# Three pieces of a state-space scan moved from VectorE to ScalarE and GpSimd

## The edit

Three pieces leave VectorE's list. Of the eight pairs of states of a step, pair 4 is weighed in two moves: ScalarE reads the sums from PSUM and multiplies them by C (`scale_states`), and GpSimd multiplies the result by phi (`weigh_states`). The sum over states is copied from PSUM by ScalarE into a tile `stage` (`copy_y`), and GpSimd adds that to y. The product of dt and x is GpSimd's. Semaphores are counted anew for it. The matrix `pick` is replaced by a slice of the identity, so that its memory is free for `stage`.

```diff
@@ -102,6 +102,7 @@
 NT = len(TERMS) * DE
 DBC = B * R + 2 * B * N
 PR, ZR, LEAD = 4, 3, 2
+ACT_PAIR = 4
...
+        stage = sb("n_stage", [EM, TILES * ROWS])
...
+        by_dve = lambda pairs: pairs - (pairs + 7 - ACT_PAIR) // 8
...
-                if i >= 3:
-                    pe.wait_ge(w_done, i - 2)
+                if i >= 3 and (i - 3) % 8 == ACT_PAIR:
+                    pe.wait_ge(scaled, (i - 3) // 8 + 1)
+                elif i >= 3:
+                    pe.wait_ge(w_done, by_dve(i - 2))
...
-                    pe.wait_ge(y_added, ci)
+                    pe.wait_ge(y_copied, ci)
...
+                    act.wait_ge(w_done, 7 * (j - PR + 1))
+                    act.wait_ge(weighed, j - PR + 1)
...
+            def scale_states(j):
+                i = 8 * j + ACT_PAIR
+                act.wait_ge(tri_mm, i + 1)
+                for h in range(2):
+                    n = 2 * ACT_PAIR + h
+                    col = j % B * 2 * N + N + n
+                    ins = nc.scalar.activation(xs[0:ROWS + 1, j % B, n * E:(n + 1) * E],
+                                               ps_s[0:ROWS + 1, i % 3, h * E:(h + 1) * E], ACT.Copy,
+                                               scale=bc[0:ROWS + 1, group_of(j) % 2, chunk_of(j) % GCH, col:col + 1])
+                ins.then_inc(scaled, 1)
+            def copy_y(ci):
+                act.wait_ge(y_mm, ci + 1)
+                if ci:
+                    act.wait_ge(y_added, ci)
+                nc.scalar.activation(stage[:, :], ps_y[:, 0:TILES * ROWS], ACT.Copy).then_inc(y_copied, 1)
             for s_ in range(FROM, UNTIL):
                 j = s_ + 2
                 if real(j):
@@ -577,11 +601,17 @@
                     guard_log(j, 0)
                     decay(j, 4)
                     guard_log(j, 1)
+                    if real(s_):
+                        scale_states(s_)
                     decay(j, 5)
                     gain(j, 0)
                     guard_log(j, 2)
                     gain(j, 1)
                     gain(j, 2)
+                elif real(s_):
+                    scale_states(s_)
+                if s_ % 2 == 0 and real(s_ - 2):
+                    copy_y((s_ - 2) // 2)
...
+            def times_x(g):
+                cols = slice(0, width[g])
+                pool.wait_ge(soft, TILES * (g + 1))
+                if g:
+                    pool.wait_ge(xg_in, 16 * g)
+                if g >= 3:
+                    pool.wait_ge(x_mm, first[g - 2])
+                if width[g] < held[g]:
+                    link(pool, part_step, p_.memset(dtx[:, g % 3, :, width[g]:held[g]], 0.0))
+                xi = xi_of(g)
+                p_.tensor_tensor(dtx[:, g % 3, :, cols], dt[:, :, cols], xi[:, :, ::-1] if g // GPK % 2 else xi,
+                                 ALU.mult).then_inc(dtx_done, 1)
...
+            def weigh_states(j):
+                pool.wait_ge(scaled, j + 1)
+                pair = lambda ap: ap.rearrange("p (n g e) -> p n g e", n=2, e=DE)
+                n = 2 * ACT_PAIR
+                x = pair(xs[0:ROWS, j % B, n * E:(n + 2) * E])
+                state = phi[0:ROWS, j % PR, :].rearrange("p (g n e) -> p n g e", n=N, e=DE)[:, n:n + 2]
+                p_.tensor_tensor(x, x, state, ALU.mult).then_inc(weighed, 1)
             def halve(j, i):
                 if j and i == 0:
                     pool.wait_ge(quad_done, j)
-                pool.wait_ge(w_done, 8 * j + 2 * i + 2)
+                if i == ACT_PAIR // 2:
+                    pool.wait_ge(weighed, j + 1)
+                pool.wait_ge(w_done, by_dve(8 * j + 2 * i + 2))
...
+            def add_y(ci):
+                k, c = ci // NCH, ci % NCH
+                lo, hi = c * ROWS, min((c + 1) * ROWS, L)
+                pool.wait_ge(y_copied, ci + 1)
+                pool.wait_ge(set_up, 4 + TILES)
+                if ci:
+                    pool.wait_ge(y_added, ci)
+                src = stage[:, :].rearrange("p (t l) -> p t l", l=ROWS)
+                if k < 2:
+                    y = s.ysum[:, :, ::-1] if k % 2 else s.ysum[:, :, :]
+                    ins = p_.tensor_tensor(y[:, :, lo:hi], y[:, :, lo:hi], src[:, :, 0:hi - lo], ALU.add)
+                else:
+                    y = s.ysum[:, :, :].rearrange("p t (h w) -> p t w h", w=W)
+                    y = y[:, :, ::-1, ::-1] if k % 2 else y
+                    cuts = sorted({lo, hi, min(-(-lo // H) * H, hi), max(hi // H * H, lo)})
+                    for a, e in zip(cuts, cuts[1:]):
+                        if (e - a) % H == 0 and a % H == 0:
+                            yy = y[:, :, a // H:e // H, :]
+                            pp = src[:, :, a - lo:e - lo].rearrange("p t (w h) -> p t w h", h=H)
+                        else:
+                            yy = y[:, :, a // H, a % H:a % H + e - a]
+                            pp = src[:, :, a - lo:e - lo]
+                        ins = p_.tensor_tensor(yy, yy, pp, ALU.add)
+                ins.then_inc(y_added, 1)
...
+                    weigh_states(s_)
                     halve(s_, 2)
                     add_halves(s_, 0)
                     halve(s_, 3)
                     add_halves(s_, 2)
                     add_quads(s_)
+                if s_ % 2 == 0 and real(s_ - 2):
+                    add_y((s_ - 2) // 2)
+                if (g := due(s_, DT_LEAD)) is not None:
+                    times_x(g)
...
+                if p == ACT_PAIR:
+                    return
...
-                    if g is not None and p == 1:
-                        times_x(g)
...
-                if s_ % 2 == 0 and real(s_ - 2):
-                    add_y((s_ - 2) // 2)
...
```

More of the change, by code:

```diff
@@ L153, in _ @@
             sp.dma_start(s.tri[:, :], d["tri"]).then_inc(scan_in, 16)
-            sp.dma_start(s.pick[:, :], d["pick"]).then_inc(scan_in, 16)
             for t, n in ((0, 1), (1, 5), (2, 2 + NPIECE)):
@@ L160, in _ @@
                 sp.dma_start(s.xi_dram[1, :, SLOT[t], :], s.xi_turned[:, SLOT[t], :]).then_inc(s.turned_stored, 16)
-            sp.wait_ge(scan_in, 48)
+            sp.wait_ge(scan_in, 32)
             sp.wait_ge(xp_in, 16)
@@ L326, in scan @@
             sem("n_y_mm"))
-        soft, phi_done, log_done, g_done = sem("n_soft"), sem("n_phi_done"), sem("n_log_done"), sem("n_g_done")
+        y_copied, soft, phi_done, log_done, g_done = sem("n_y_copied"), sem("n_soft"), sem("n_phi_done"), sem("n_log_done"), sem("n_g_done")
         dbc_copied, dtx_done, cum_step, cum_done, bc_copied, x_done, w_done, y_added, pads = (
@@ L333, in scan @@
             Count(sem("n_half_step")), sem("n_quad_done"))
+        scaled, weighed = sem("n_scaled"), sem("n_weighed")
         xg_in, zc_out, wdt_in = sem("n_xg_in"), sem("n_zc_out"), [sem(f"n_wdt_in{i}") for i in range(2)]
@@ L471, in fill @@
                         mm = nc.tensor.matmul(ps_z[0:ROWS, i % 2, c * 64:(c + 1) * 64],
-                                              dbc[:, c * ROWS:(c + 1) * ROWS], s.pick[:, :], start=True, stop=True)
+                                              dbc[:, c * ROWS:(c + 1) * ROWS], s.ident[0:DBC, B * R:DBC], start=True, stop=True)
                     mm.then_inc(bc_mm, 1)
@@ L547, in decay @@
                 if q == 0 and j >= PR:
-                    act.wait_ge(w_done, 8 * (j - PR + 1))
+                    act.wait_ge(w_done, 7 * (j - PR + 1))
+                    act.wait_ge(weighed, j - PR + 1)
                 if q == 0 and j == 0:
@@ L661, in _ @@
                                            ).then_inc(set_up, 1)
+                if s_ == UNTIL - 1:
+                    pool.wait_ge(y_added, STEPS // 2)
                 if s_ >= 0 and s_ % KSTEPS == 10 and s_ // KSTEPS + 1 < K:
@@ L714, in copy_bc @@
                 if g >= 2:
-                    dve.wait_ge(w_done, 8 * first[g - 1])
+                    dve.wait_ge(w_done, 7 * first[g - 1])
+                    dve.wait_ge(scaled, first[g - 1])
                 v_.tensor_copy(bc[0:ROWS, g % 2, 0:n, :],
@@ L718, in copy_bc @@
                                ).then_inc(bc_copied, 1)
[L720 to L731, removed]
             def running_sum(g, u):
@@ L744, in keep_sums @@
                 v_.tensor_copy(cum_last[:, :], dt[:, :, width[g] - 1]).then_inc(cum_done, 1)
[L746 to L769, removed]
             for s_ in range(FROM, UNTIL):
@@ L789, in _ @@
                     copy_bc(g)
-            dve.wait_ge(y_added, STEPS // 2)
 def gate(nc, d, s):
@@ L1757, in lay_out @@
     d["wdt"], d["xp"] = wdt.reshape(B * R, K, TILES, EM), xpl
-    d["pick"] = np.eye(DBC, dtype=f)[:, B * R:]
     d["tri"] = np.zeros((ROWS + 1, ROWS + 1), f)
@@ L1837, in persist_scan @@
     s.wdt = s.keep(ctx, "wdt", B * R, 2, TILES, EM)
-    s.tri, s.pick = s.keep(ctx, "tri", ROWS + 1, ROWS + 1), s.keep(ctx, "pick", DBC, 2 * B * N)
+    s.tri = s.keep(ctx, "tri", ROWS + 1, ROWS + 1)
     s.a_part, s.eye = s.keep(ctx, "a_part", NT, K * GD * N, dt=BF16), s.keep(ctx, "eye", NT, DE)
```

## What the kernel has to compute

```python
dlt = jax.nn.softplus(dlt)
dA = dlt[..., None] * A_log[None, :, :, None, :]
phi = jnp.exp(-jnp.cumsum(dA, axis=3))
dbx = dlt[..., None] * jnp.swapaxes(b, 2, 3)[:, :, None] * xs[..., None]
h = phi * jnp.cumsum(dbx / (phi + 1e-12), axis=3)
y = jnp.einsum('bkdln,bknl->bkdl', h, c) + Ds[None, :, :, None]
```

## The kernel as it stood

| | |
|---|---|
| Time, median of 3 (range) | 2627.94 us (2624.68 to 2634.76) |
| Profiled execution: its time, its span | 2628.72 us, 2625.9 us |
| VectorE busy | 2181.8 us (83%) |
| TensorE busy | 2157.6 us (82%) |
| ScalarE busy | 1768.9 us (67%) |
| GpSimd busy | 1431.3 us (55%) |
| Granted TensorE clock, mean | 0.916 |

### Profiler output for the unedited kernel

The page is one execution under the profiler, slowest core; times in us unless marked ns, Lnnn a source line. Parts: engine busy times, 40 slices in busy tenths (PEclk is TensorE's granted clock), DMA queues, the critical chain, the costliest instruction groups (busy, mean ns, idle before and its releaser), DMA issues. The chain is left out here.

```text
span 2625.9 us, 31517 instructions
## 1 busy us (share of the span) xinstructions
PE 2157.6 (82%) x8970; PEld 1323.9 (50%) x8970; DVE 2181.8 (83%) x5544; ACT 1768.9 (67%) x2305; POOL 1431.3 (55%) x1215
## 2 busy tenths in 40 slices
PE   6578888888888888888888888888888883689995
PEld 3244544545445445445444545444544441479982
DVE  7489999899999999999999999999995598543336
ACT  2287778777877877787787877877882643423336
POOL 3456676566576657658656765766765274000001
PEclk9689899899999999899999998999999996789996
DMA  2320221122122112212211212212111100102011
GB/s 64 132 58 25 48 50 42 26 54 53 22 54 48 34 35 55 50 23 55 47 35 40 55 30 44 55 28 43 40 24 50 28 0 0 35 1 53 23 44 31
DMA packets 229103, 107.03 MB, mean 41 GB/s; under 512 B 193459, under 2 KB 225003, under 8 KB 227496
## 3 DMA queue, kind: packets, MB, share of 16 engines
q1 hardware_dynamic: 228656, 104.38, 18.3%
q0 software_dynamic: 112, 0.53, 0.1%
q10 hardware_dynamic: 168, 0.12, 0.0%
HBM read 74.76 MB, written 30.21 MB: 40 GB/s over the span
## 5 line engine op out<-in xcount | busy, mean ns | idle before, releaser
L481 PE MATMUL n_ps_s<-s_u,s_tri 123*123 123x384 f32 (+1 forms) x2432 | 1098.7, 540 | 190.1 <-DVE s_u L695 188.4
L624 POOL TENSOR_TENSOR n_half<-s_u 122x384 f32<-122x384 f32 x608 | 617.4, 1022 | 590.8 <-DVE s_u L695 584.5
L695 DVE SCALAR_TENSOR_TENSOR s_u<-s_phi,n_bc,n_ps_s 123x192 f32<-123x192 f32 x2432 | 887.3, 406 | 44.2 <-PE n_ps_s L481 44.0
L685 DVE SCALAR_TENSOR_TENSOR s_u<-s_u,n_bc,n_ps_x 122x192 f32<-122x192 f32 x2432 | 888.5, 406 | 9.4 <-ACT s_u L569 6.6
L552 ACT ACTIVATE s_phi<-n_ps_z 123x512 f32<-123x512 f32 x912 | 527.6, 594 | 346.0 <-PE n_ps_z L451 343.0
L481 PEld LDWEIGHTS n_ps_s<-s_u,s_tri 123*123 123x123 f32 (+1 forms) x2432 | 385.3, 197 | 435.1 <-issue 250.1
L564 ACT ACTIVATE s_u<-s_phi,s_eps 122x1024 f32<-122x1024 f32 x456 | 522.2, 1145 | 0.0
L569 ACT ACTIVATE s_u<-s_u 122x1024 f32<-122x1024 f32 x456 | 465.5, 1057 | 0.0
L451 PEld LDWEIGHTS n_ps_z<-n_ad,n_z 96*123 96x123 bf16 x1824 | 254.1, 149 | 404.0 <-issue 229.9
L451 PE MATMUL n_ps_z<-n_ad,n_z 96*123 96x256 bf16 x1824 | 370.6, 298 | 90.5 <-issue 58.8
L628 POOL TENSOR_TENSOR n_half<-n_half 122x384 f32<-122x384 f32 x304 | 318.9, 1049 | 11.9
(11 more groups left out here) (209 smaller groups left out, 2285.4 us busy)
## 6 DMA issues: line engine op xcount, KB each, us to landing
n_z<-zc_scratch SPq DMA_DIRECT2D x912, 45.8 KB, 2.8
zc_scratch<-n_parts SPq DMA_DIRECT2D x48, 366.0 KB, 2.9
n_xg<-xi_scratch SPq DMA_DIRECT2D x15, 732.0 KB, 5.0
s_tw<-in_tw SPq DMA_DIRECT2D x8, 648.0 KB, 4.8
xi_scratch<-s_phi SPq DMA_DIRECT2D x3, 1152.0 KB, 4.2
xi_scratch<-s_u SPq DMA_DIRECT2D x3, 1152.0 KB, 8.1
p_ti<-in_ti SPq DMA_DIRECT2D x8, 432.0 KB, 3.7
zc_scratch<-n_parts SPq DMA_DIRECT2D x12, 274.5 KB, 2.6
```

The source lines that it names most:

```text
L481: nc.tensor.matmul(ps_s[0:ROWS + 1, i % 3, 0:2 * E], s.tri[0:n, :], xs[0:n, j % B, p * 2 * E:(p + 1) * 2 * E], start=True, stop=True).then ...
L624: p_.tensor_tensor(half[:, i, :], x[:, 0:2 * E], x[:, 2 * E:4 * E], ALU.add).then_inc(halved, 1)
L685: ins = v_.scalar_tensor_tensor(by_gd(xs[0:ROWS, j % B, n * E:(n + 1) * E]), by_state(gs[0:ROWS, j % 2, :], n), scalar(j, ROWS, 0, n), by_ ...
L695: ins = v_.scalar_tensor_tensor(by_gd(xs[0:ROWS + 1, j % B, n * E:(n + 1) * E]), by_state(phi[0:ROWS + 1, j % PR, :], n), scalar(j, ROWS + ...
```

## Forecast, written ahead of the run

The prediction took VectorE, busy 281.2 of 300 us, to pace the scan. A gain of 1.47 us a step less 0.6 us for waiting left 0.85 us, 130 us over 152 steps, so 2500 us, range 2430 to 2585 us.

## Measured

Slower: a run takes 0.62% more time than it did.

The changed kernel takes 2647.48 us (median of 7 runs, 2643.01 to 2653.27) against 2627.94 us: ratio 1.0062, 95% interval 1.0047 to 1.0076. It is slower, by about 0.6%. The interval lies clear of 1, and every run of the changed kernel is slower than the slowest of 7 runs of the kernel before (2636.65 us). Its profiled execution has a span of 2651.4 us.

What follows compares the result with a forecast made beforehand.

Steps and rivals of the forecast that it cites:

- 0.6 us a step for waiting: In the scan: 0.6 us a step allowed for engines waiting on one another, taken off the 1.47 us gain.
- VectorE's running sums waiting for GpSimd's slower product: In the scan: VectorE's running sums wait for dt times x from GpSimd; within the 0.6 us a step.
- late halving: On GpSimd: splits of dt delay halving, holding VectorE's next drive and TensorE's sum over states; within 0.6 us a step.
- the two splits of dt would be late: On GpSimd: two splits, 2.83 us and a cast each, in consecutive steps, make halving late.
- 1.47 us a step as the gain without waits: In the scan: work off VectorE shrinks the 12.36 us step by 1.47 us, 223 us in all.
- 130 us forecast: Whole scan of 152 steps: 0.85 us a step left after waiting, 130 us gained.
- the load of each engine: Per scan step after the change: VectorE 10.9 us, ScalarE 10.5 us, GpSimd some 10.3 us.
- about 0.75 us: ScalarE, per step: two weighings of 192 elements and half a copy of 366 add about 0.75 us.
- The rival with GpSimd at twice the price: GpSimd's strided weighing and turned sums take twice plain time; 12.7 us a step, about 2680 us; slower given 0.08.
- that side of the line: Whole kernel: the changed kernel comes out slower than before, chance 0.08.
- The plain price: On GpSimd: weighing near 1.02 us, product 2.83 us, y's sum about 1 us every second step.

## Looking back

### Why the prediction was wrong

- **The main cause.** The change made the kernel slower because GpSimd's added work sits ahead of its second split of dt, and SyncE, whose list held the store of that split ahead of the next load of z, could not start the load. TensorE's wait for z rose from 46.9 to 105.4 us in the stretch from 300 to 1800 us. In the mean of 18 groups the split ended 1.4 us later, counted from ScalarE's last gain, and TensorE was ready for z 2.0 us sooner, to no use. With the load put ahead of the store, one edit that changes no engine's work, the changed kernel took 2530.44 us instead of 2647.48 us and that wait was gone. The Trainium skill, "DMA: Bandwidth & Descriptors", section "Issuing engines are not separate DMA queues", says that starting transfers from several engines saves only the time of the sequencer, which it calls usually small. Here what counted was not that time but a wait for another engine that stood in SyncE's list: the same transfers in another order gave 117 us. No run here started them from another engine.
- **The account.** The scan from the first step's gain to the last grew by 22.0 us (1840.6 to 1862.6 us). Its 19 steps with the wait grew by 46.8 us (289.2 to 336.0) and the 19 behind them by 18.5 us (187.5 to 206.0), since ScalarE's longer list catches up more slowly (mostly 9.39 us for such a step before, 10.38 after); all other steps together shrank by 43.3 us. The gain was there and was paid back at the group's border.
- **The first step that failed: 0.6 us a step for waiting, and where.** The prediction named two places: VectorE's running sums waiting for GpSimd's slower product, and late halving that holds VectorE's next drive and TensorE's sum over states. Measured in 1500 us, they were 12.0, 12.9 and 0.3 us, and 13.7, 17.7 and 21.7 us with the load first. It saw that the two splits of dt would be late, but followed them only to other engines, not to SyncE, whose place in the order it did not read. The kernel before already showed the wait, 46.9 us once per group, under "issue" in the list of waits. In size the allowance was near: the wait for z grew by 58.5 us in 1500 us, 0.5 us for each of some 119 steps. That was luck, since it came from another place than those named.
- **The second step that failed: 1.47 us a step as the gain without waits.** The prediction took VectorE's lost work off an average step of 12.36 us, as if VectorE paced all of it. That average held the wait for z and the softplus step, which the change cannot shorten (16.77 us before, 17.00 after, by the mean over 18 groups). A plain step fell from 10.40 and 10.85 us in the first half of the scan, and 10.40 and 11.21 us near its end, to 10.01 and 10.38 us: 0.4 to 0.6 us, because ScalarE's list then sets its length. With the load first in both kernels (2577.30 and 2530.44 us) the change gave 46.9 us, not the 130 us forecast.
- **Nearly right: the load of each engine.** The prediction put VectorE at 10.9 us a step, ScalarE at 10.5 and GpSimd at 10.3. By the same reckoning the changed kernel has 1672/14 = 119.4 steps of 12.56 us in the 1500 us, and 10.7, 10.7 and 10.2 us of work in each. In a plain step ScalarE and not VectorE sets the pace. One plain step of ScalarE in the changed kernel (timeline; an idle time would stand in brackets):

```profile
701.22 0.72 ACT L585 ACTIVATE s_u<-n_ps_s,n_bc 123x192 f32<-123x192 f32 x2
701.83 0.60 ACT L559 ACTIVATE s_phi<-n_ps_z 123x512 f32<-123x512 f32 x1
702.31 1.07 ACT L576 ACTIVATE s_u<-s_u 122x1024 f32<-122x1024 f32 x1
703.25 1.16 ACT L571 ACTIVATE s_u<-s_phi,s_eps 122x1024 f32<-122x1024 f32 x1
704.29 2.01 ACT L576 ACTIVATE s_u<-s_u 122x1024 f32<-122x1024 f32 x2
706.19 0.49 ACT L594 ACTIVATE n_stage<-n_ps_y 128x366 f32<-128x366 f32 x1
706.54 1.73 ACT L559 ACTIVATE s_phi<-n_ps_z 123x512 f32<-123x512 f32 x3
708.55 0.60 ACT L559 ACTIVATE s_phi<-n_ps_z 123x512 f32<-123x512 f32 x1 [0.27 <-PE n_ps_z L455]
709.04 1.14 ACT L571 ACTIVATE s_u<-s_phi,s_eps 122x1024 f32<-122x1024 f32 x1
710.08 0.59 ACT L559 ACTIVATE s_phi<-n_ps_z 123x512 f32<-123x512 f32 x1
710.56 1.15 ACT L571 ACTIVATE s_u<-s_phi,s_eps 122x1024 f32<-122x1024 f32 x1
711.60 0.73 ACT L585 ACTIVATE s_u<-n_ps_s,n_bc 123x192 f32<-123x192 f32 x2
```

  The step lasts 10.38 us and has 0.27 us of idle time: ScalarE's list is the floor of a plain step. The two weighings take 0.61 us of it (701.83 - 701.22) and the copy of y, every second step, 0.35 us (706.54 - 706.19): 0.79 us a step. The prediction wrote about 0.75 us, but its rate of 1 ns an element gives 2 x 0.192 + 0.183 = 0.57 us: the sum was wrong, and its result came out near by luck.
- **The rival with GpSimd at twice the price** did not come: the strided weighing took 1.08 us against 1.05 us for a plain halving of the same 384 elements. Only y's sums that are cut and turned cost more, 38.2 us for 27 of the 60, or 1.4 us each against 0.89 us for a whole one. The kernel ended on that side of the line all the same, by another road. The plain price, about twice VectorE's, was in the prediction's sum. The Trainium skill, "GPSIMD Engine Reference", section 3.1 (Elementwise — side-by-side cycle accounting), gives an elementwise fp32 addition of 2048 elements as 1.96 times VectorE's time. The trace agrees for dt times x, a product of at most 1464 elements: it went from 1608 to 3120 ns, 1.94 times. A whole addition of y, 366 elements, went from 524 to 894 ns, 1.71 times, but VectorE read one of its operands from PSUM.

### What to carry to other kernels

Work moved to an engine with idle time can make what stands behind it late: follow what that engine signals to whoever waits for it, to the lists of the DMA queues too, and ask what stands behind each wait there. A store that waits for a late producer belongs behind the loads that are ready. And take the gain of a plain step from plain steps, since an average holds waits that the change cannot touch and may lengthen.

### What the runs showed of the hardware

- After TensorE's 5.74 us without work in the changed kernel, the next triangular products took 1.49 us for two where they had taken 0.81 us. The granted clock was 1.00 (2.4 GHz) from 900 to 933.7 us and 0.50 (1.2 GHz) from 939.4 to 945.2 us. ScalarE, which had waited 5.00 us, then waited another 1.05 and 1.11 us for TensorE's next products. So the wait for z cost more than its own length. The kernel before, with 2.95 us without work, shows the same: a mean granted clock of 0.57 from 933.3 to 937.1 us, and further waits of 0.80 and 1.11 us.
- GpSimd and VectorE sometimes slowed together. Right after the softplus step of one group, in the timeline of the changed kernel:

```profile
973.61 2.84 POOL L677 TENSOR_TENSOR n_half<-s_u 122x384 f32<-122x384 f32 x2
973.69 1.95 DVE L814 TENSOR_TENSOR_SCAN n_dt<-n_dt 128x488 f32<-128x488 f32 x1 [0.78 <-POOL s_low L640]
...
976.19 1.30 DVE L814 TENSOR_TENSOR_SCAN n_dt<-n_dt 128x488 f32<-128x488 f32 x1
```

  Two halvings took 2.84 us beside a scan, 0.99 and 1.89 us, where one takes 1.05 us in the mean, and that scan 1.95 us where the next took 1.30 us. The scan ended 1.04 us after the first halving, and the second halving 0.82 us after the scan, as if each had waited for the one ahead of it. Of GpSimd's operations on 384 elements, 18 of 1064 took over 1.2 us in the kernel before and 32 of 1216 in the changed one, and every one of these overlapped a scan on VectorE. What the two engines shared was not tried.
